# Two fused convolution layers on one core: the second layer's statistics closed in two steps

## The chip, the cores and the metric

The kernel runs on one core of one Trainium2 chip. The core has a matrix engine (PE, TensorE), a vector engine (DVE, VectorE), a scalar engine (ACT, ScalarE), a general engine (POOL, GpSimd) and SyncE (SP), which here only issues DMAs. Every engine runs its own instructions in order, and they wait for one another through semaphores. The metric is the device time of one execution in microseconds (us). Lower is better.

## The reference

The input `x` is 16 images of 256 channels of 128x128 float32 pixels. Two layers follow one another, and each adds its result to its input.

```python
# layer 0: group norm over 32 groups (no scale or shift), then
y  = [inverse Haar of a depthwise conv of one Haar band of channels 0..63, 16 channels per band] ++ [channels 64..255 as they are]
x1 = x + silu(y * scale + shift)              # scale, shift: folded batch norm, per channel
# layer 1: group norm of x1 over its own 32 groups, then a 1x1 convolution
W  = softplus(P) * mask + 1e-3 * eye          # 256 x 256
x2 = x1 + einsum('oi,bihw->bohw', W, (x1 - mean) / sqrt(var + eps))
```

The normalisation of layer 1 is folded into its matrix: each input channel's column of `W` is multiplied by the channel's reciprocal root, the identity is added for the residual, and the means become one bias per output channel. The matrix of an image is therefore known only when the statistics of all of `x1` of that image are complete.

## The kernel before

**Tiling.** The 256 channels are four groups of 64: A = (0, ...), which takes the Haar path, and B, C, D = (1, ...), (2, ...), (3, ...), which do not. An image is cut into 8 positions; a tile holds one group at one position, 128 partitions (64 channels, upper and lower image half) by 1024 pixels. An image is thus 32 tiles ("units"). The list `UNITS` (L78) is the order in which they pass through layer 0. The pixels stay in SBUF in a ring of slots (`xs`).

**What an image's pass does.** DVE takes `bn_stats` of each tile (L569), closes a group's statistics (`statistics`, L605), PE averages them over channels with a small matmul (`group_stats`, L284, L288), and DVE makes scale and shift by a reciprocal root of three Newton steps (`scales`, L612; `rsqrt`, L521). ACT makes the silu of each unit into one of two halves of a PSUM tile (`unit`, L361), DVE adds it to the tile and sums it (`add_unit`, L635), and ACT squares the new tile for the second layer's sum of squares (`square`, L353). POOL does the vertical half of the Haar transform (`vertical`, L475), the 3x3 convolution of a pair of positions (`convolve`, L436, 17 instructions) and its edges; DVE does the horizontal half (`haar`, L573).

**Between two images.** After unit 31 DVE waits until all squares are there, reduces sums and squares of all four groups (`statistics2`, L650), waits for PE's average, takes four roots at once (`weights`, L657), and then writes its part of the matrix `lhs`; ACT writes the other part (`cross`, L388). PE multiplies the averaged means by `W` for the bias (`bias_sums`, L290) and then starts on the image's products. DVE adds the two halves of the bias (`bias_out`, L681) after unit 0 of the next image.

**Second layer.** PE goes through 32 steps `e` per image, each of four groups `g` (L315). One (e, g) is 4 matmul records of the trace. The result of a step is moved from PSUM into `stage` with the bias added, by DVE or ACT (`empty`), and SP stores it. This runs beside the first layer of the next image: period n of the loops holds the products of image n and the first layer of image n+1.

**What sets the order.** Tables written by hand. `EVENTS` (L83) says after which unit DVE closes which statistics (number 4 is the second layer's), `STATS_AT` (L87) at which (e, g) PE takes the average, `OUT_DVE` and `OUT_ACT` (L89) after which unit an engine empties which step, `SQ_AT` (L93) the squares, `HAAR_*` and `BN_*` (L97 to L104) DVE's Haar and statistics of tiles, `V_BEFORE` (L107) which vertical part POOL does ahead of which convolution. SP loads the tiles of later images when PE has finished a position (`LOADS`, L246). Images 1 to 12 run in a loop of three turns with four images each.

**Opening.** SP loads four A tiles, then the parameters and the three weight arrays, then the other tiles. DVE waits for all of them (L539), makes `W` (L540 to L544, with two functions of ACT between), folds the batch norm, and then takes the statistics of B.

## Time and profile before

| | us |
|---|---|
| median of 3 runs | 2312.09 (2306.15 to 2319.34) |
| the profiled execution | 2306.29 |
| its span | 2304.5 |
| busy: PE / DVE / ACT / POOL | 1913.4 / 1907.7 / 1671.6 / 1377.6 |
| DMA | 540.28 MB, mean 234 GB/s |

The span runs from the first instruction to the last; 1.8 us of the execution lie around it. The busy time of an engine is the time in which it runs an instruction, not the time in which it could not do anything else. PE is idle for the first 170 us or so, in which the first image passes through layer 0 alone, and DVE for the last 113 us, in which the last image's products run alone.

### The profile page before, as it was taken

To read this page: it belongs to the slowest core of one execution; us is meant where nothing else is said; L and a number is where in the kernel's file an instruction comes from. 1 tells how busy PE (TensorE), PEld (TensorE's weight loads), DVE (VectorE), ACT (ScalarE), POOL (GpSimd) and SP (SyncE) were. 2 spreads that over 40 slices of the span, in tenths; PEclk is the share of its full clock that TensorE was granted. 3 is DMA by queue.
4 is the path that set the end of the run, shared out by engine and by line. 5 is a ranking of instruction groups with operands and counts; after the bars stand their busy time and mean duration, and the time that the engine had idled before them with its cause. 6 is when DMAs were issued, how large, how long until landed. Compare 5 with 4: busy or idle time off the path is not lost.

```text
span 2304.5 us, 35074 instructions
## 1 busy us (share of the span) xinstructions
PE 1913.4 (83%) x8608; PEld 855.1 (37%) x8608; DVE 1907.7 (83%) x4329; ACT 1671.6 (73%) x2368; POOL 1377.6 (60%) x1574
## 2 busy tenths in 40 slices
PE   0009989898998979889898988989798998989899
PEld 0004434343443434334343433434343443434354
DVE  6878988988889888988899898889888898898600
ACT  1767778777877758778687877868687887868733
POOL 4866667584765647566675856667485666748100
PEclk9999999999998989999999999999999999989999
DMA  7305767676775757777676766767677776767334
GB/s 307 146 0 204 288 221 274 224 274 224 264 286 209 266 201 253 259 256 272 212 284 229 276 236 248 267 214 285 222 260 252 256 279 217 275 225 274 137 146 155
DMA packets 214176, 540.28 MB, mean 234 GB/s; under 512 B 16448, under 2 KB 17344, under 8 KB 213952
## 3 DMA queue, kind: packets, MB, share of 16 engines
q1 hardware_dynamic: 213952, 537.84, 64.8%
q8 instruction: 74, 1.21, 0.2%
q14 instruction: 150, 1.23, 0.2%
HBM read 269.34 MB, written 268.44 MB: 233 GB/s over the span
## 4 chain that ended last, share of the span: by engine, by line
DVE 33%; PE 30%; issue 13%; DMA 11%; ACT 5%; DVEq 3%; POOLq 2%; SPq 2%; POOL 1%; ACTq 0%
PE mm L315 30%; DVE bnst L569 11%; DMA xs<-in_x 10%; DVE xs L639 7%; DVE stage L647 3%; ACT silu L384 3%; DVE sm L531 2%; DVE cpad L580 2%; DVEq L607 2%; POOLq L450 2%; DVE st L608 1%; DVE silu L534 1%; ACT junk L358 1%; SPq L239 1%; POOL lv L451 1%
## 5 line engine op out<-in xcount | busy, mean ns | idle before, releaser
L315 PE MATMUL mm<-xs,lhs 64*128 64x512 f32 x8192 | 1866.0, 611 | 42.2 <-ACT stage L350 20.8
L315 PEld LDWEIGHTS mm<-xs,lhs 64*128 64x128 f32 x8192 | 810.3, 193 | 1026.0 <-issue 894.4
L639 DVE SCALAR_TENSOR_TENSOR xs<-xs,silu 128x1024 f32<-128x1024 f32 x512 | 614.3, 1211 | 89.3 <-ACT silu L384 69.7
L569 DVE BATCH_NORM_STATS2 bnst<-xs 128x6 f32<-128x512 f32 x1024 | 634.1, 680 | 57.7 <-DMA xs<-in_x 56.4
L454 POOL TENSOR_TENSOR u<-u,lv 128x512 f32<-128x512 f32 x512 | 650.7, 1271 | 42.7
L384 ACT ACTIVATE silu<-xs,pas_b,pas_s 128x1024 f32<-128x1024 f32 x384 | 456.2, 1199 | 231.3 <-DVE pas_b L632 165.6
L350 ACT ACTIVATE stage<-mm,bias 128x1024 f32<-128x1024 f32 x347 | 381.7, 1105 | 285.6 <-PE mm L315 256.6
L358 ACT ACTIVATE junk<-xs 128x1024 bf16<-128x1024 f32 x512 | 537.7, 1050 | 59.6 <-DVE xs L639 48.4
L451 POOL TENSOR_SCALAR lv<-cpad,cn 128x512 f32<-128x512 f32 x512 | 354.5, 692 | 89.9 <-issue 89.9
L485 POOL TENSOR_SCALAR lv<-xs,cn 128x512 f32<-128x512 f32 x128 | 89.4, 699 | 379.8 <-DMA xs<-in_x 225.5
L381 ACT ACTIVATE silu<-u,acts 128x256 f32<-128x256 f32 x512 | 258.6, 555 | 35.3 <-DVE xs L639 29.5
L288 PE MATMUL silu<-st,cn 128*128 128x2 f32 (+1 forms) x158 | 34.9, 291 | 279.2 <-DVE st L609 245.7
L647 DVE TENSOR_SCALAR stage<-mm,bias 128x1024 f32<-128x1024 f32 x165 | 211.3, 1281 | 44.9 <-DMA out_x<-stage 23.7
L487 POOL TENSOR_TENSOR lv<-lv,xs 128x512 f32<-128x512 f32 x128 | 163.4, 1277 | 10.7
L451 POOL TENSOR_SCALAR u<-cpad,cn 128x512 f32<-128x512 f32 x64 | 44.3, 692 | 205.1 <-DVE cpad L580 141.5
L580 DVE SCALAR_TENSOR_TENSOR cpad<-lv,cn 64x64 f32<-64x64 f32 (+1 forms) x352 | 148.9, 423 | 11.7 <-POOL lv L487 7.6
L288 PEld LDWEIGHTS silu<-st,cn 128*128 128x128 f32 x158 | 28.0, 222 | 340.5 <-DVE st L609 290.1
L358 ACT ACTIVATION_READ_ACCUMULATOR junk<-xs 128x1 f32 x512 | 95.8, 187 | 0.0
L461 POOL TENSOR_SCALAR u<-u,edge_m 128x8 f32<-128x8 f32 (+2 forms) x224 | 76.2, 352 | 23.5 <-issue 22.3
L531 DVE SCALAR_TENSOR_TENSOR sm<-silu,sm 128x1 f32<-128x1 f32 x396 | 74.2, 219 | 8.5
L396 ACT ACTIVATE lhs<-wt,rs 64x192 f32<-64x192 f32 x96 | 43.4, 452 | 7.3 <-DVE rm L669 4.0
L534 DVE SCALAR_TENSOR_TENSOR silu<-sm,silu 128x1 f32<-128x1 f32 (+1 forms) x226 | 37.3, 165 | 8.9 <-DVE sm L531 1.4
(63 smaller groups left out, 347.0 us busy)
## 6 DMA issues: line engine op xcount, KB each, us to landing
xs<-in_x SPq DMA_DIRECT2D x512, 512.0 KB, 5.1
out_x<-stage SPq DMA_DIRECT2D x512, 512.0 KB, 3.5
stage<-in_P_t SPq DMA_DIRECT2D x1, 256.0 KB, 6.3
stage<-in_mask_t SPq DMA_DIRECT2D x1, 256.0 KB, 6.6
stage<-in_eye_t SPq DMA_DIRECT2D x1, 256.0 KB, 6.8
cn<-in_params SPq DMA_DIRECT2D x1, 111.0 KB, 6.1
```

Of the source, the lines that this page charges most:

```text
L315: last = pe.matmul(mm[m][:, bank * HALF:(bank + 1) * HALF], lhs[lanes, g, out_columns(g, m)], xs[lanes, slot(g, q, wrap), h * HALF:(h + 1) ...
L350: act.activation(stage[:, m, :], mm[m][:, :], ACT.Identity, bias=bias[:, wrap % 2, m:m + 1]).then_inc(emptied[m], 1)
L358: act.activation(junk[:, :], chunk_of(g, q, wrap), ACT.Square, accum_out=squares[:, g, q:q + 1]).then_inc(squared, 1)
L381: last = act.activation(pixels[:, a, c, :, :], u[:, pb % URING, QROWS * j:QROWS * (j + 1), :], ACT.Silu, scale=acts[:, k:k + 1], bias=acts ...
L384: last = act.activation(to, chunk_of(g, q, wrap), ACT.Silu, scale=pas_s[:, g:g + 1], bias=pas_b[:, g:g + 1])
L451: pool.tensor_scalar(dst, c, taps[:, tap:tap + 1], 0.0, ALU.mult, ALU.add).then_inc(prod_done, 1)
L454: last = pool.tensor_tensor(acc, acc, prod, ALU.add)
L487: pool.tensor_tensor(l, l, src[:, 0], ALU.add).then_inc(lv_done, 1)
L569: last = dve.bn_stats(bnst[:, g % 2, 2 * q + h, :], chunk_of(g, q, wrap)[:, h * HALF:(h + 1) * HALF])
L580: return dve.scalar_tensor_tensor(out=cpad[to, pb % CRING, row:row + rows, 1:QW + 1], in0=pairs[of, 1, i:i + rows, :], scalar=sign_h[of, : ...
L639: dve.scalar_tensor_tensor(out=x1, in0=x1, scalar=1.0, in1=silu[:, (i % 2) * CHUNK:(i % 2 + 1) * CHUNK], op0=ALU.mult, op1=ALU.add, accum_ ...
L647: dve.tensor_scalar(stage[:, m, :], mm[m][:, :], bias[:, wrap % 2, m:m + 1], None, ALU.add) \
```

## The change

- The first four events keep their units, the second layer's statistics are closed in two steps: event 4 (groups A, B, C) after unit 27, event 5 (group D) after unit 31. For that `UNITS` is reordered so that all eight D tiles are the last units.
- `statistics2` reduces three groups, or one. `weights` becomes `first_roots` (three roots, at unit 28), `last_root` (one root, after unit 31), and `weights(N, groups)`, which writes DVE's part of the matrix for A, B, C ahead of the last root and for D behind it. ACT's `cross` is called for A, B, C and then for D.
- On PE, the average of event 5 stands at the start of the image's products; then come six products (steps 0 and 1 of groups A, B, C), then `bias_sums`, then the two of group D. `bias_out` on DVE moves ahead of unit 0 of the next image.
- `rsqrt` takes the negative variance and makes its first guess by one multiplication of the bits read as an integer, in place of a shift and a subtraction. `scales` loses one instruction more.
- The parameters are loaded first, then twelve tiles of B and A, then the weight arrays. `W` is made up at unit 22 of the first image; its raw part (L540) follows the first statistics.
- All tables are new. DVE empties 9 steps an image, and ACT 23, where it was 11 and 21. `V_BEFORE` is 4, 6, 8, 8.

```diff
-UNITS = B_ORDER[0:8] + A_ORDER[0:4] + C_ORDER[0:7] + A_ORDER[4:8] + D_ORDER[0:1] + C_ORDER[7:8] + D_ORDER[1:8]
+UNITS = (B_ORDER[0:8] + A_ORDER[0:4] + C_ORDER[0:5] + A_ORDER[4:5] + C_ORDER[5:6] + A_ORDER[5:6] + C_ORDER[6:8] +
+    A_ORDER[6:8] + D_ORDER[0:8])
+FIRST_LOADS = B_ORDER[0:1] + A_ORDER[0:2] + B_ORDER[1:4] + A_ORDER[2:3] + B_ORDER[4:6] + A_ORDER[3:4] + B_ORDER[6:8]
+WEIGHTS_AT = 22
-EVENTS = {3: 0, 10: 2, 21: 3, 29: 1, 31: 4}
+EVENTS = {3: 0, 10: 2, 21: 3, 27: 4, 29: 1, 31: 5}
-STATS_AT = {(4, 0): 0, (12, 0): 2, (22, 3): 3, (30, 0): 1, (31, 0): 4}
+STATS_AT = {(4, 2): 0, (12, 1): 2, (22, 1): 3, (27, 3): 4, (30, 1): 1}
+BEGIN = [(0, 0), (0, 1), (0, 2), (1, 0), (1, 1), (1, 2), (0, 3), (1, 3)]
+LAST_STATS = 0
-OUT_DVE = {3: [2], 6: [5], 8: [8], 14: [13, 14], 17: [17], 18: [18], 19: [19], 23: [23], 28: [27], 30: [29]}
+OUT_DVE = {4: [4], 6: [5], 8: [8], 13: [13], 14: [14], 16: [16], 18: [18], 19: [19], 30: [30]}
...
+SQ_AT = {2: [0], 4: [1, 2, 3, 4], 7: [5, 6], 8: [7], 10: [8, 9], 13: [10, 11, 12], 16: [13, 14], 19: [15, 16],
+    20: [17, 18, 19], 22: [20, 21], 25: [22, 23], 28: [24], 30: [25, 26, 27, 28, 29, 30], 31: [31]}
...
+HAAR_OWN = {0: [4], 7: [5], 8: [6], 11: [7]}
+HAAR_NEXT = {22: [0], 24: [1], 25: [2], 31: [3]}
+BN_A_NEXT = {22: [0, 1], 29: [2], 31: [3]}
...
-V_BEFORE = [3, 5, 8, 8]
+V_BEFORE = [4, 6, 8, 8]
...
+                if multiplies:
+                    for k, (e, g) in enumerate(BEGIN):
+                        if k == LAST_STATS:
+                            group_stats(n, 5, prepares)
+                        if (e, g) == (0, GROUPS - 1):
+                            bias_sums(n)
+                        products(n, wrap, e, g)
...
-                small(chain, dve.tensor_scalar(a, v, eps, floor, ALU.add, ALU.max))
-                dve.tensor_scalar(hv, a, -0.5, None, ALU.mult)
-                small(chain, dve.tensor_scalar(i0.bitcast(I32), a.bitcast(I32), 1, None, ALU.logical_shift_right))
-                small(chain, dve.tensor_scalar(y.bitcast(I32), i0.bitcast(I32), -1.0, float(0x5F3759DF), ALU.mult, ALU.add))
+                small(chain, dve.tensor_scalar(a, negative, eps, -floor, ALU.subtract, ALU.min))
+                dve.tensor_scalar(hv, a, 0.5, None, ALU.mult)
+                small(chain, dve.tensor_scalar(y.bitcast(I32), a.bitcast(I32), -0.5, float(0x5F3759DF - 2 ** 30), ALU.mult, ALU.add))
...
+                    elif event == 5:
+                        statistics2(N, 5, chain)
+                        weights(N, (0, 1, 2))
+                        last_root(N, chain, after)
+                        weights(N, (3,))
+                        bias_out(N, wrap_n, chain)
```

## Rows read from the trace of the kernel before

**Rows 1.** The page, its first part: busy us (share of the span) and instructions.

```profile
PE 1913.4 (83%) x8608; PEld 855.1 (37%) x8608; DVE 1907.7 (83%) x4329; ACT 1671.6 (73%) x2368; POOL 1377.6 (60%) x1574
```

**Rows 2.** Windows: from:to, length, busy by engine, granted clock, DMA share, GB/s.

```profile
178.47:2065.01 1886.54, 1681.51 (x7540) 741.66 (x7538) 1671.21 (x3767) 1445.67 (x2058) 1204.95 (x1372) 0.95 0.70 250
2065.01:2189.93 124.92, 115.12 (x531) 50.97 (x527) 96.14 (x212) 99.79 (x142) 60.20 (x71) 0.97 0.57 207
2189.93:2304.50 114.57, 110.13 (x512) 56.89 (x512) 1.68 (x7) 37.75 (x37) 0.00 (x0) 1.00 0.40 152
```

**Rows 3.** Waits, whole span: engine and line, what for, total us, times, longest.

```profile
DVE xs L639 <- ACT silu L384: 69.7, 59, 4.4
...
DVE bnst L569 <- DMA xs<-in_x: 56.4, 55, 4.1
...
DVE stage L647 <- DMA out_x<-stage: 23.7, 16, 2.7
...
DVE stage L647 <- PE mm L315: 19.7, 25, 2.2
```

**Rows 4.** Timeline between two images (mid-run): start, us, engine, line, [idle before].

```profile
1115.24 1.21 DVE L639 SCALAR_TENSOR_TENSOR xs<-xs,silu 128x1024 f32<-128x1024 f32 x1
...
1117.78 0.18 DVE L654 TENSOR_REDUCE st<-sums 128x4 f32<-128x32 f32 x1 [0.32 <-ACT junk L358]
...
1118.54 0.16 DVE L663 TENSOR_SCALAR gs<-silu 128x4 f32<-128x4 f32 x1 [0.48 <-PE silu L288]
...
1122.36 0.16 DVE L669 TENSOR_TENSOR rm<-gs,rs 128x4 f32<-128x4 f32 x1
...
1122.58 1.06 PE L297 MATMUL silu<-rm,wt 64*128 64x1 f32 x16 [1.30 <-DVE rm L669]
...
1123.60 14.10 PE L315 MATMUL mm<-xs,lhs 64*128 64x512 f32 x64
...
1125.98 1.22 DVE L639 SCALAR_TENSOR_TENSOR xs<-xs,silu 128x1024 f32<-128x1024 f32 x1
```

**Rows 5.** Groups by line and form: count | busy us, mean ns | idle us before them.

```profile
L384 ACT ACTIVATE silu<-xs,pas_b,pas_s 128x1024 f32<-128x1024 f32 x384 | 456.2, 1199 | 231.3 <-DVE pas_b L632 165.6 <-DVE bias L685 40.5 <-DVE xs L639 22.6
L350 ACT ACTIVATE stage<-mm,bias 128x1024 f32<-128x1024 f32 x347 | 381.7, 1105 | 285.6 <-PE mm L315 256.6 <-DMA out_x<-stage 26.5 <-issue 1.6
...
L396 ACT ACTIVATE lhs<-wt,rs 64x192 f32<-64x192 f32 x96 | 43.4, 452 | 7.3 <-DVE rm L669 4.0
...
L527 DVE TENSOR_SCALAR silu<-silu 128x1 int32<-128x1 int32 x64 | 9.9, 155 | 0.0
L617 DVE TENSOR_SCALAR gs<-silu 128x2 f32<-128x2 f32 x64 | 9.7, 151 | 4.4 <-PE silu L288 3.6 <-PE silu L328 0.7
```

**Rows 6.** Timeline of DVE in the first layer, mid-run.

```profile
1144.68 1.22 DVE L639 SCALAR_TENSOR_TENSOR xs<-xs,silu 128x1024 f32<-128x1024 f32 x1 [1.59 <-ACT silu L384]
...
1146.96 1.28 DVE L647 TENSOR_SCALAR stage<-mm,bias 128x1024 f32<-128x1024 f32 x1
1148.16 3.65 DVE L569 BATCH_NORM_STATS2 bnst<-xs 128x6 f32<-128x512 f32 x6
```

**Rows 7.** Timeline of DVE and POOL in the opening and image 0.

```profile
10.95 0.69 DVE L540 SCALAR_TENSOR_TENSOR u<-stage 128x512 f32<-128x512 f32 x1 [10.95 <-DMA stage<-in_eye_t]
...
30.18 0.69 POOL L451 TENSOR_SCALAR u<-cpad,cn 128x512 f32<-128x512 f32 x1 [2.19 <-DVE cpad L580]
...
51.00 2.41 DVE L580 SCALAR_TENSOR_TENSOR cpad<-lv,cn 128x256 f32<-128x256 f32 x3 [4.57 <-POOL lv L487]
...
128.72 1.22 DVE L639 SCALAR_TENSOR_TENSOR xs<-xs,silu 128x1024 f32<-128x1024 f32 x1 [7.24 <-ACT silu L381]
```

**Rows 8.** Timeline of PE, and a window, before the products that start at 1123.60 (columns as above).

```profile
1109.90 0.58 PE L288 MATMUL silu<-st,cn 128*128 128x2 f32 x2 [7.18 <-DVE st L609]
1110.42 6.39 PE L315 MATMUL mm<-xs,lhs 64*128 64x512 f32 x16
...
1108.00:1116.00 8.00, 6.10 (x16) 2.94 (x18) 7.20 (x23) 2.22 (x3) 1.75 (x2) 0.51 0.00 1
```

More of the change, by code:

```diff
@@ L299, in bias_sums, with products @@
                 last.then_inc(bias_mm, 1)
-            def period(n, wrap, products, prepares, after=True):
-                N = n + 1
+            def products(n, wrap, e, g):
+                s, m = e // 2, e % 2
+                q, h = AT[s // 2], s % 2
+                if g == 0 and not (isinstance(n, int) and n * STEPS + s == 0):
+                    pe.wait_ge(emptied[m], n * STEPS + s)
+                if e == 0:
+                    pe.wait_ge(own_ready, n * GROUPS + (g + 1))
+                    pe.wait_ge(cross_ready, n * GROUPS + (g + 1))
+                for lanes, bank in ((low, 0), (high, 1)):
+                    last = pe.matmul(mm[m][:, bank * HALF:(bank + 1) * HALF], lhs[lanes, g, out_columns(g, m)],
+                                     xs[lanes, slot(g, q, wrap), h * HALF:(h + 1) * HALF],
+                                     start=g == 0, stop=g == GROUPS - 1)
+                if g == GROUPS - 1:
+                    last.then_inc(mm_done, 1)
@@ L386, in unit, with cross @@
                 last.then_inc(silu_done, 1)
[L388 to L391 removed]
+            def cross(n, groups):
+                act.wait_ge(rm_ready, n * 2 + (2 if 3 in groups else 1))
+                if 0 in groups and not (isinstance(n, int) and n == 0):
                     act.wait_ge(mm_done, n * EVICTS)
[L393 removed]
+                for g in groups:
                     of, _, rest = home(g)
@@ L671, in weights @@
+            def weights(N, groups):
+                if 0 in groups and not (isinstance(N, int) and N == 0):
                     dve.wait_ge(mm_done, N * EVICTS)
-                for g in range(GROUPS):
+                for g in groups:
                     of, own, rest = home(g)
@@ L702, in period @@
                 if not prepares:
-                    chain[1] = (n - 1) * steps["each"] + steps["first"] + steps["last"]
-                    bias_out(n, wrap, chain)
                     return
```

182 lines of the change are left out of this document (92 added, 90 removed).

## The prediction

> **What bounds the kernel now.** I read the page first, then the windows by stage, then the waits, then the timeline between two images, and last the opening. The page shows DVE and PE equally busy, at 83% each [rows 1], and that says little: PE has nothing to do while the first image passes layer 0, and DVE nothing while the last image is multiplied. The windows say more. From unit 0 of image 1 to unit 0 of image 15 there are 14 periods in 1886.54 us, 134.75 us each; in them DVE is busy 119.4 us, PE 120.1, ACT 103.3 and POOL 86.1 [rows 2]. The last image's 512 matmul records take 110.13 us at full clock [rows 2], 0.86 us for one (e, g) of four records. PE's 120 us a period hold more than these 110, since the granted clock is 0.95 there [rows 2]: PE waits for DVE's statistics near the end of an image (7.18 us in the row of L288), the clock goes to its lower level (0.51 granted is 1.2 of 2.4 GHz), and 16 records that take 3.44 us at full clock take 6.39 [rows 8]. So DVE sets the pace and PE follows it. DVE's 15 us of idle time a period are some 3 us of hand-overs between short instructions and waits: for ACT's silu, for loaded tiles, for the store of a stage half, for PE's result [rows 3]. Those four sum to 169.5 us over the span, of which the last image's pass, where ACT sets the pace, holds some 17 and the first some 6; the rest is some 10 us a period.
>
> **The change on DVE, per period.** Away go two evictions. One is 1.28 us, but the next instruction starts 1.20 us after it [rows 6]: -2.4 us. Each of the four `scales` loses the instruction at L617 and the shift at L527, 0.151 and 0.155 us [rows 5], with 0.04 us of hand-over each (the row of L654 starts at 1117.78, lasts 0.18, and its chain goes on in such steps): 4 x 0.39 = -1.5 us. The new forms (a multiplication of integer bits, a `tensor_scalar` with two pointers) are not in the trace; the nearest rows are 0.15 us and, for a 128x1 with other operands, no more than 0.25, so a period's cost lies between -0.3 and +0.5 of what I take, and I take zero as most rows of that size stand there. To them come two chains for one. The chain of four roots runs from 1118.54 to 1122.52, 3.98 us [rows 4]. With three columns it loses the shift (0.2) and three single-column steps of 0.15: 3.35 us. The last root is about a `scales` after the change, 2.65 us. With a second pair of reductions (0.3) this is 6.3 for 3.98, +2.3 us. Sum of work: -2.4 - 1.5 + 2.3 = **-1.6 us a period**.
>
> **The change between two images.** Before, unit 31's add ends at 1116.45 and the next unit 0's add starts at 1125.98, 9.5 us later [rows 4], and the bias costs 0.3 us right behind it: 9.8. PE begins its products 7.15 us after that add [rows 4]. After, counted from the end of the last add: ACT squares the last tile (1.25), makes silu 0 (1.20), empties step 31 (1.10) and writes A's cross part (0.45) [rows 5], so PE begins at 4.05. It does six products (5.16), then the bias sums (1.06) [rows 4], done at 10.3. DVE has a `bn_stats` pair (1.2, moved here from before unit 31) and a Haar part (1.1), reduces until 2.6, writes three groups of the matrix (of the 3.4 us from 1122.52 to 1125.98 three quarters, 2.5) until 5.1, takes the last root until 7.8, the fourth group until 8.3, and waits for the bias until 10.3. Unit 0 starts at 10.7. This wait of **+2.0 us** is new: `bias_out` stands in DVE's own queue ahead of unit 0, and behind it stand ACT's silu of unit 1 and everything after. What goes is the wait for the squares (0.32), now under the moved `bn_stats`, and the wait for PE's average (0.48) [rows 4], now under the matrix writes: **-0.8 us**. PE's earlier start is worth less than 3.1 us: step 2 must wait until ACT has emptied step 0, behind silu 1, at about 13.1, where PE was there at 14.0 before. It leads by 1 us there and by 2.4 at step 7, where before it also waited for evictions and statistics.
>
> **The waits inside the image.** At unit 5 DVE waits 1.6 us for the silu that its own `scales` of unit 4 held back [rows 6]; now the eviction of step 4 stands in that place: -1.6. At unit 10 it waits about 1.7 us for C tiles whose loads follow PE's step 7 (the largest single part of the 56.4 us of row 2 of [rows 3]); DVE reaches them about 1 us earlier than before, and they land 2.4 earlier: -1.7, at best, and 0 if the loads line up behind stores. PE's results (19.7 us in all) and the stage halves (23.7) [rows 3] are 3.1 us a period over 14; with two evictions fewer on DVE and PE ahead, I take -2.3 of these. Sum of waits with the two above: -1.6 - 1.7 - 2.3 - 0.8 + 2.0 = **-4.4 us**, with ends of -8 (all of these waits gone, PE at full clock, a hand count of the whole image gives a period of 125.0 us) and +3 (the bias wait longer, nothing else gone). Together with the work: -6.0, a period of **128.7 us**; times 14, **-84 us**.
>
> What hides the costs moved elsewhere: ACT gets 2 x 1.1 us more, and two chains to wait for; it is busy 103.3 of 134.75 [rows 2]. At unit 30 it has six squares, one eviction and then silu 31, some 9.8 us after silu 30. DVE meanwhile adds unit 29, takes three `bn_stats` pairs, closes B's statistics, adds, makes the scale and empties step 30, about 11 us. That cover is thin, and if it fails DVE waits at unit 31.
>
> **The opening.** Before, DVE starts at 10.95, when the last of the weight arrays has landed, makes `W` first, and POOL's first convolution starts at 30.18 [rows 7]. DVE then waits 4.57 us at 51.00 for the vertical part that POOL does behind that convolution [rows 7]; the next Haar part, which the second convolution needs, follows unit 0 at 54.6 (51.00 + 2.41 + 1.2). After, the parameters land at about 4, the batch norm is folded by about 10, and the Haar parts 0 to 2 lie between the `bn_stats` until about 17.5. The fourth A tile is the eleventh load, at 1.28 us each about 17, so POOL does the four vertical parts until 19 and starts to convolve there, 11 us earlier. The next vertical part then ends 2 us after the convolution, at 40, the Haar part behind unit 0 begins, 14 us earlier, and the second convolution with it. POOL's chain of convolutions holds DVE again at 128.72 with 7.24 us [rows 7]; it stays ahead by as much, or by 18 as no vertical part stands between the edges and the third. Behind it DVE has to make up `W` (3.1 us) and take the early roots (3.7), and has one unit, one `bn_stats` pair and two `scales` less. I take **-15 us** for unit 0 of image 1, between -9 (POOL held by a later load) and -20.
>
> **The end.** The last period lacks the statistics of B for a next image; ACT sets its pace and empties two steps more, +1 or 2 us. PE starts 4 us earlier, as ACT has no silu there, but spends 1.06 us on the bias inside, and waited long before, so that its clock may be low for the six products. I take **-3 us**, between -5 and +3.
>
> **Sum.** -84 - 15 - 3 = -102 us against the profiled execution of 2306.3, whose span is 2304.5: 2204 us. The median of the three runs is 2312.1, 0.25% above that execution, so the forecast for a median is **2206 us**.
>
> **A rule of the skill against this change.** The trace shows that PE's clock falls to 1.2 GHz after PE has stood idle for 7.18 us and that the work behind takes nearly twice as long [rows 8]. The Trainium skill ("TensorE: Matmul & The Clock Gate", "HAM oscillation — how this bites in real kernels") says the same of idle gaps that recur in a loop: each burst behind one starts at half clock. Here this matters anew, since a burst now stands between the last statistics and the bias that DVE waits for. What that would cost is the second rival.
>
> **The rivals.**
> - *The waits stay* (0.22). Every DVE wait is tied to PE and the loads behind it, and PE resynchronises with DVE at each statistic. Then a period gains the work and little else, 1.2 us: -17 - 15 - 3 = -35, 2277 us. For it: tables for such a chain are only as good as their timing. Against it: PE needs 110 us at full clock and has more slack than DVE.
> - *The bias behind slow products* (0.08), slower. PE waits for B's statistics before step 30 and again for the last statistics. If the clock is at its lower level when it begins, six products last 10.3 us and not 5.2, and DVE's wait for the bias grows from 2.0 to 7.2. With the work (-1.6), the waits of the boundary (-0.8) and none of the others gone, a period costs +4.8: +67 - 18 = +49, 2361 us. It makes the kernel slower from a bias wait of 3.7 us on, if the other waits stay. The last two lie ahead of every image, and the low clock is met at some image starts already; but then usually before them.
> - *All waits clear* (0.15). A period of 125 us: -137 - 18 - 4 = -159, 2153 us.
> - *The change does not do what it says* (0.05): the two-step close costs as much as it saves, and only the opening counts against new stalls at unit 31 of about 1 us: 2305 us.
>
> The forecast itself has 0.50, with its own range of 2170 to 2245.
>
> **How the numbers follow.** Range 2152 to 2280, which leaves out the slower rival, the last one and the outermost of the third. About 0.5% is what a measurement of this kernel can tell from no change. Faster: 0.50 + 0.22 + 0.15 = 0.87; same: 0.05; slower: 0.08.
>
> **What would show it.** Right: 128 to 129.5 us between unit 0 of successive images; DVE waits about 2 us for the bias sums at each image, none at unit 5, under 1 us for tiles at unit 10; unit 0 of image 0 at about 33 us with the wait for POOL behind it, and unit 0 of image 1 at about 163; DVE busy 117.8 us a period. Wrong: a bias wait of over 4 us with a granted clock near 0.5 in the six products; DVE idle at unit 31 for ACT's silu; DMA waits at units 10 and 29 as long as before.

## The result, and the profile after

The kernel with the change takes 2278.26 us (median of 4 runs, 2271.81 to 2283.07) beside 2311.35 us for the kernel before (4 runs, 2306.15 to 2319.34). The ratio is 0.9852 with a 95% interval of 0.9814 to 0.989: faster by 33 us. The prediction had 105 us. The direction is right, the size is a third of the forecast, and the time is that of the first rival (2277 us), in part by luck, as the section behind the experiments says. The profiled execution took 2279.5 us with a span of 2277.7.

The page of the changed kernel, its row of busy times:

```profile
PE 1927.9 (85%) x8640; PEld 847.8 (37%) x8640; DVE 1903.4 (84%) x4363; ACT 1707.1 (75%) x2398; POOL 1377.8 (60%) x1574
```

Against [rows 1], DVE's busy time is 4.3 us less and ACT's 35.5 us more, in a span that is 26.8 us shorter. The windows of the changed kernel, cut at the same events as in [rows 2] with the first image's pass ahead of them (length, busy by engine, granted clock, DMA share, GB/s):

```profile
42.39:170.00 127.61, 11.55 (x54) 7.12 (x56) 113.52 (x266) 80.97 (x125) 88.73 (x100) 1.00 0.20 78
170.00:2039.10 1869.10, 1692.24 (x7562) 740.92 (x7560) 1660.81 (x3796) 1479.05 (x2086) 1204.14 (x1372) 0.96 0.71 253
```

The 14 periods take 1869.10 us where they took 1886.54, so one is 133.51 us and not 134.75. The loss and gain by stretch:

| stretch | before | after | gain | forecast |
|---|---|---|---|---|
| start to unit 0 of image 0 | 53.4 | 42.4 | 11.0 | 20 or so |
| to unit 0 of image 1 | 125.0 | 127.6 | -2.6 | |
| both | 178.5 | 170.0 | 8.5 | 15 |
| 14 periods | 1886.5 | 1869.1 | 17.4 | 84 |
| image 15 to the end | 239.5 | 238.6 | 0.9 | 3 |
| span | 2304.5 | 2277.7 | 26.8 | 102 |

Nearly all that is missing is missing from the periods. I summed DVE's busy time and each of its waits between unit 0 of image 1 and unit 0 of image 15, and divided by 14:

| DVE, us per period | before | after | forecast of the difference |
|---|---|---|---|
| busy | 119.37 | 118.63 | -1.6 |
| waits for ACT's silu | 3.3 | 3.5 | -1.6 |
| for loaded tiles | 3.9 | 2.9 | -1.7 |
| for PE's result and the stage halves | 2.9 | 1.7 | -2.3 |
| between the images (squares, average) | 1.1 | 0 | -0.8 |
| for the bias sums | 0 | 2.3 | +2.0 |
| hand-overs and the turn of the loop | 4.2 | 4.5 | 0 |

The boundary and the bias came about as forecast, the loaded tiles to two thirds. The silu, the busy time and a part of the stage waits did not. One execution of the kernel is not all of them: the first execution of e1 below, the same program, took 2259.7 us, and its trace has 1.6 us a period for the bias sums and 3.2 for silu. The waits of the changed kernel (engine and line, what for, total us, times, longest):

```profile
DVE xs L668 <- ACT silu L405: 74.3, 60, 4.6
...
ACT stage L367 <- DMA out_x<-stage: 53.2, 51, 2.2
...
DVE bnst L600 <- DMA xs<-in_x: 42.4, 53, 2.8
...
DVE pt L732 <- PE silu L307: 38.0, 16, 5.1
...
DVE stage L676 <- DMA out_x<-stage: 10.0, 13, 1.3
```

And one row of the same view of the kernel before, not shown ahead of the prediction:

```profile
ACT stage L350 <- DMA out_x<-stage: 26.5, 20, 3.3
```

Beside [rows 3]: DVE's wait for a stage half fell from 23.7 to 10.0 us, and ACT's rose from 26.5 to 53.2. The wait went with the evictions to the engine that now has them; the prediction took it off DVE and put it nowhere. DVE's wait for silu is 74.3 us and was 69.7. At unit 5 most of it has gone, as forecast; it has come up at others. ACT's timeline around units 10 to 14 of a period in the middle of the run shows how (start, us, engine, line, count, [idle before]):

```profile
1137.77 1.11 ACT L367 ACTIVATE stage<-mm,bias 128x1024 f32<-128x1024 f32 x1 [0.81 <-DMA out_x<-stage]
...
1141.88 1.11 ACT L367 ACTIVATE stage<-mm,bias 128x1024 f32<-128x1024 f32 x1 [1.07 <-DMA out_x<-stage]
1149.79 1.11 ACT L367 ACTIVATE stage<-mm,bias 128x1024 f32<-128x1024 f32 x1 [6.80 <-PE mm L321]
1150.80 2.33 ACT L405 ACTIVATE silu<-xs,pas_b,pas_s 128x1024 f32<-128x1024 f32 x2
1153.07 1.04 ACT L375 ACTIVATE junk<-xs 128x1024 bf16<-128x1024 f32 x1
...
1154.23 1.06 ACT L375 ACTIVATE junk<-xs 128x1024 bf16<-128x1024 f32 x1
...
1155.41 1.06 ACT L375 ACTIVATE junk<-xs 128x1024 bf16<-128x1024 f32 x1
...
1156.47 2.32 ACT L405 ACTIVATE silu<-xs,pas_b,pas_s 128x1024 f32<-128x1024 f32 x2
```

ACT stands 6.80 us in front of the eviction of step 12, since `OUT_ACT` puts steps 11 and 12 both after unit 11 and PE has not done step 12. Behind it in ACT's queue stand the silu of units 12 and 13, then three squares that `SQ_AT` puts at unit 13, then the silu of unit 14. DVE and PE in the same stretch, DVE first:

```profile
1140.54 3.66 DVE L600 BATCH_NORM_STATS2 bnst<-xs 128x6 f32<-128x512 f32 x6 [2.79 <-DMA xs<-in_x]
...
1144.91 0.38 DVE L640 SCALAR_TENSOR_TENSOR st<-st 128x1 f32<-128x1 f32 x1
...
1152.04 1.22 DVE L668 SCALAR_TENSOR_TENSOR xs<-xs,silu 128x1024 f32<-128x1024 f32 x1 [0.85 <-ACT silu L405]
...
1157.69 1.22 DVE L668 SCALAR_TENSOR_TENSOR xs<-xs,silu 128x1024 f32<-128x1024 f32 x1 [2.09 <-ACT silu L405]
```

```profile
1145.35 0.58 PE L298 MATMUL silu<-st,cn 128*128 128x2 f32 x2 [2.92 <-DVE st L640]
1145.86 5.49 PE L321 MATMUL mm<-xs,lhs 64*128 64x512 f32 x12
```

So DVE waits for a tile (2.79), closes C's statistics late (event 2, after unit 10), PE waits for them (2.92), ACT waits for PE (6.80), and DVE pays again at units 12 (0.85) and 14 (2.09). PE is slow here too: the window of its products behind the wait, in the columns of the windows above, has a granted clock of 0.50.

```profile
1145.86:1149.70 3.84, 3.84 (x11) 1.77 (x12) 3.44 (x17) 0.00 (x0) 3.42 (x4) 0.50 0.53 208
```

ACT waits there for eight records, which at full clock take 1.7 us and here twice that, so that some 1.7 of its 6.80 us are the clock's (an estimate from these rows). The clock is low at this place in 8 of the 14 periods. The rest is the order of four queues. Averaged over the 14 periods, the silu wait at unit 5 fell from 2.0 to 0.5 us and that at unit 23 from 0.6 to nothing; it rose at unit 14 from 0.6 to 1.9, at unit 3 from 0.1 to 0.5 and at unit 12 from nothing to 0.5.

The stretch between two images, DVE, PE and POOL in three fences:

```profile
1090.77 0.16 DVE L685 TENSOR_REDUCE st<-sums 128x1 f32<-128x8 f32 x1
...
1095.92 0.59 DVE L714 TENSOR_TENSOR rm<-gs,rs 128x1 f32<-128x1 f32 x1
1096.55 1.50 DVE L725 SCALAR_TENSOR_TENSOR lhs<-wt,rs,cn 64x64 f32<-64x64 f32 x2
1100.32 0.16 DVE L732 COPY pt<-silu 128x2 f32<-128x2 f32 x1 [2.28 <-PE silu L307]
...
1100.65 1.22 DVE L668 SCALAR_TENSOR_TENSOR xs<-xs,silu 128x1024 f32<-128x1024 f32 x1
```

```profile
1082.31 0.38 PE L298 MATMUL silu<-st,cn 128*128 128x2 f32 x2 [4.35 <-DVE st L640]
...
1091.06 0.38 PE L298 MATMUL silu<-st,cn 128*128 128x2 f32 x2 [1.22 <-DVE st L687]
1092.37 7.12 PE L321 MATMUL mm<-xs,lhs 64*128 64x512 f32 x24 [0.93 <-ACT lhs L417]
1099.32 0.95 PE L307 MATMUL silu<-rm,wt 64*128 64x1 f32 x16
```

```profile
1095.82 0.69 POOL L509 TENSOR_SCALAR lv<-xs,cn 128x512 f32<-128x512 f32 x1
1096.59 1.36 POOL L511 TENSOR_TENSOR lv<-lv,xs 128x512 f32<-128x512 f32 x1
```

The order of [rows 4] has turned as the prediction said: PE begins before the last root and DVE waits for the bias sums, 2.28 us here. The six products took 7 us, not 5.16, and the granted clock says why. Here are the windows of the six products of three images, this one first:

```profile
1092.37:1099.32 6.95, 6.95 (x24) 3.03 (x26) 5.19 (x19) 2.23 (x5) 3.99 (x4) 0.75 0.86 323
1227.66:1232.91 5.25, 5.25 (x24) 2.42 (x26) 4.58 (x19) 2.23 (x5) 3.18 (x4) 1.00 1.02 380
827.85:836.14 8.29, 8.29 (x26) 3.50 (x27) 4.17 (x9) 2.23 (x5) 3.91 (x4) 0.63 0.61 214
```

DVE waited for the bias sums 2.28, 0.20 and 4.85 us in them. At full clock the six products take the forecast time. In this execution they met the lower level in 11 of the 15 images after the first, in that of e1 which took 2259.7 us in 4. In the image shown the clock was low behind the 4.35 us wait for B's statistics, back at full from 1086.6, and low again from 1093.4, after PE had waited 1.22 and 0.93 us. The mechanism of the second rival is thus there, but mostly at a third of its price: 1.7 us and not 5.1. DVE's own part also ran longer: L714 took 0.59 us and two instructions of L725 1.50. POOL's rows say why: L714 starts at 1095.92 within POOL's L509 and ends at 1096.51, as that does; L725 starts at 1096.55 and POOL's next at 1096.59. The last section comes back to it.

### The profile page after: what moved, and what is told of

It reads as the page before. It is cut to its first block, busy times and chain, and to the rows that moved or that the text cites. A ratio compares the mean times of both kernels' runs of the same rounds, so it can differ in the third digit from the quotient of the medians.

```text
span 2277.7 us, 35305 instructions
## 1 busy us (share of the span) xinstructions
PE 1927.9 (85%) x8640; PEld 847.8 (37%) x8640; DVE 1903.4 (84%) x4363; ACT 1707.1 (75%) x2398; POOL 1377.8 (60%) x1574
## 3 DMA queue, kind: packets, MB, share of 16 engines
q14 instruction: 153, 1.25, 0.2%
## 4 chain that ended last, share of the span: by engine, by line
PE 28%; DVE 23%; DMA 16%; issue 13%; ACT 12%; DVEq 2%; POOLq 2%; ACTq 1%; SPq 1%; POOL 1%
PE mm L321 27%; DMA xs<-in_x 9%; DVE bnst L600 8%; DMA out_x<-stage 7%; DVE xs L668 6%; ACT stage L367 4%; ACT silu L405 4%; ACT junk L375 4%; DVE stage L676 2%; DVE cpad L611 2%; DVEq L638 1%; POOLq L474 1%; DVE st L639 1%; DVE sm L554 1%; PE silu L298 1%
## 5 line engine op out<-in xcount | busy, mean ns | idle before, releaser
L321 PEld LDWEIGHTS mm<-xs,lhs 64*128 64x128 f32 x8192 | 799.4, 193 | 1053.1 <-issue 870.4
L668 DVE SCALAR_TENSOR_TENSOR xs<-xs,silu 128x1024 f32<-128x1024 f32 x512 | 615.8, 1214 | 86.7 <-ACT silu L405 74.3
L600 DVE BATCH_NORM_STATS2 bnst<-xs 128x6 f32<-128x512 f32 x1024 | 633.8, 680 | 43.2 <-DMA xs<-in_x 42.4
L367 ACT ACTIVATE stage<-mm,bias 128x1024 f32<-128x1024 f32 x377 | 414.5, 1105 | 293.6 <-PE mm L321 236.8
L509 POOL TENSOR_SCALAR lv<-xs,cn 128x512 f32<-128x512 f32 x128 | 89.7, 701 | 400.5 <-DMA xs<-in_x 243.0
L298 PE MATMUL silu<-st,cn 128*128 128x2 f32 (+1 forms) x190 | 40.4, 282 | 260.2 <-DVE st L640 201.8
L676 DVE TENSOR_SCALAR stage<-mm,bias 128x1024 f32<-128x1024 f32 x135 | 173.0, 1281 | 26.6 <-PE mm L321 16.3
L611 DVE SCALAR_TENSOR_TENSOR cpad<-lv,cn 64x64 f32<-64x64 f32 (+1 forms) x352 | 144.0, 409 | 8.4 <-POOL u L478 4.8
L554 DVE SCALAR_TENSOR_TENSOR sm<-silu,sm 128x1 f32<-128x1 f32 x396 | 78.8, 221 | 12.7 <-DVE silu L557 2.7
L725 DVE SCALAR_TENSOR_TENSOR lhs<-wt,rs,cn 64x64 f32<-64x64 f32 x128 | 51.5, 402 | 2.4
## 6 DMA issues: line engine op xcount, KB each, us to landing
stage<-in_eye_t SPq DMA_DIRECT2D x1, 256.0 KB, 13.9
```

The costliest lines, as they stand in the source:

```text
L321: last = pe.matmul(mm[m][:, bank * HALF:(bank + 1) * HALF], lhs[lanes, g, out_columns(g, m)], xs[lanes, slot(g, q, wrap), h * HALF:(h + 1) ...
L367: act.activation(stage[:, m, :], mm[m][:, :], ACT.Identity, bias=bias[:, wrap % 2, m:m + 1]).then_inc(emptied[m], 1)
L600: last = dve.bn_stats(bnst[:, g % 2, 2 * q + h, :], chunk_of(g, q, wrap)[:, h * HALF:(h + 1) * HALF])
L611: return dve.scalar_tensor_tensor(out=cpad[to, pb % CRING, row:row + rows, 1:QW + 1], in0=pairs[of, 1, i:i + rows, :], scalar=sign_h[of, : ...
L668: dve.scalar_tensor_tensor(out=x1, in0=x1, scalar=1.0, in1=silu[:, (i % 2) * CHUNK:(i % 2 + 1) * CHUNK], op0=ALU.mult, op1=ALU.add, accum_ ...
L676: dve.tensor_scalar(stage[:, m, :], mm[m][:, :], bias[:, wrap % 2, m:m + 1], None, ALU.add) \
```

## The experiments

Each ratio is against the kernel before, measured beside it on the same chip. "Against the changed kernel" is the difference of two such ratios times 2311 us, with e1's 0.9857 for the changed kernel; from the intervals such a difference is uncertain by 6 to 10 us, for e6 by 13.

### The changed kernel again

The same program, as the zero point of the next three.

> The changed kernel itself, as the measure for the other runs of this chip. Expected: a ratio of 0.985 to before, 2278 us, periods of 133.5 us between the first units of successive images.

Measured: 2274.98 us, 0.9857 [0.9838, 0.9877]. The result stands.

### The bias sums: later, or their sums sooner

`bias_out` behind unit 0's add, so that only unit 1's eviction and what is behind it needs the bias:

```diff
                     event, before = EVENTS.get(i), EVENTS.get(i - 1)
+                    if i == 0 and products:
+                        bias_out(n, wrap, chain)
...
                         weights(N, (3,))
-                        bias_out(N, wrap_n, chain)
```

> The changed kernel with the two bias instructions of DVE behind unit 0's add of the next image again, as before the change. Theory 1 (DVE sets the pace, and its new wait for the bias costs what it lasts): unit 0's add, 1.14 us, fills part of the 2.3 us wait, so a period becomes 1.1 us shorter, 14 to 16 us in all, about 2263 us. Theory 2 (the pace comes from elsewhere, PE or the loads; DVE's waits only move): the wait shrinks but another grows by as much, 2276 to 2280 us.

PE's bias sums after four products in place of six:

```diff
-BEGIN = [(0, 0), (0, 1), (0, 2), (1, 0), (1, 1), (1, 2), (0, 3), (1, 3)]
+BEGIN = [(0, 0), (0, 1), (0, 2), (0, 3), (1, 0), (1, 1), (1, 2), (1, 3)]
```

> The changed kernel with the bias sums on PE behind three products instead of six (order of steps 0 and 1: groups A, B, C of step 0, bias, D of step 0, then step 1). PE then waits about 1 us for the last root, and the bias is ready about 1.5 us earlier. Theory 1 (DVE sets the pace): 1.5 us a period less, about 2257 us. Theory 2 (PE sets the pace): PE loses 1 us a period, 2278 to 2292 us.

Measured: 0.9847 [0.982, 0.9874] and 0.9852 [0.9827, 0.9877], no change from e1. DVE's wait for the bias went from 2.3 us a period to 1.0 and 0.4, and the wait for silu from 3.5 to 4.7 in both. Beside e1's own trace (1.6 and 3.2) the rise is 1.5 us. The new wait, which the prediction priced as a cost, is worth nothing that these medians can tell: DVE that comes earlier waits for ACT.

### ACT's order spread

The two places in ACT's queue that the timeline above points to:

```diff
-SQ_AT = {... 13: [10, 11, 12], 16: [13, 14], ...
+SQ_AT = {... 13: [10], 14: [11], 15: [12], 16: [13, 14], ...
-OUT_ACT = {... 11: [11, 12], 16: [15], ...
+OUT_ACT = {... 11: [11], 12: [12], 16: [15], ...
```

> The changed kernel with ACT's three squares of unit 13 spread over units 13, 14 and 15, and the eviction of step 12 moved from behind unit 11 to behind unit 12. Theory 1 (the new waits of DVE for silus 12 and 14, 2.5 us a period, come from ACT's own queue: it waits 5 us at unit 11 for PE's step 12, and then has three squares ahead of silu 14): the wait at unit 14 falls from 1.9 us to under 0.7, about 1.5 us a period, about 2257 us. Theory 2 (ACT is only late because PE is): the wait moves to another unit, 2274 to 2280 us.

Measured: 2259.32 us, 0.9811 [0.9783, 0.9838]: 11 us less than the changed kernel, uncertain by 8. Waits of this kernel:

```profile
ACT silu L405 <- DVE pas_b L661: 97.6, 31, 8.3
...
DVE bnst L600 <- DMA xs<-in_x: 57.0, 58, 2.7
...
DVE xs L668 <- ACT silu L405: 42.5, 49, 4.6
```

The silu wait fell by 32 us (74.3 to 42.5; it is 68.2 in e1's trace), and the wait for tiles rose by 15 (42.4 to 57.0). Two tables, and no engine's work, were changed. ACT is not freed by it: its silus now wait 97.6 us for the scale that DVE makes, 13.9 before the edit, where the eviction of step 12 had stood in front of them.

### Less and more work on DVE, in both kernels

Two Newton steps in place of three in every reciprocal root, then four, in the changed kernel; then two in the kernel before.

```diff
-                for step in range(3):
+                for step in range(2):
```

> The changed kernel with two Newton steps in each reciprocal root instead of three: the third step is left out. This takes DVE work away and nothing else: about 0.43 us for each of five one-wide or last roots and 0.65 for the early three-wide one, 2.8 us a period. It asks what a microsecond of DVE is worth. Theory 1 (DVE sets the pace): 2.8 us a period less, 40 us in all, about 2235 us. Theory 2 (the pace comes from elsewhere): DVE's waits for loads and silus grow by most of it, 2260 to 2275 us.

> The changed kernel with four Newton steps in each root instead of three: 2.8 us more work of DVE in each period. With two steps, 2.8 us less, the time did not move by more than 6 us. Theory 3 (a ring through ACT, PE, stores and loads sets the period; DVE has slack in it both ways): 2275 to 2285 us, DVE's waits shrink. Theory 4 (DVE is in the ring and added work counts, only removed work is taken up by the next link): 14 x 2 us or more slower, 2300 to 2318 us.

> The kernel before the change with two Newton steps instead of three: the third step is left out, 4 x 0.43 + 0.8 = 2.5 us less DVE work a period. It asks whether DVE set the pace before the change, as the forecast had it. If it did: 2.5 us a period less, 35 us in all, 2274 us. If not, as in the changed kernel: 2300 to 2308 us.

| | DVE busy, page | time | ratio |
|---|---|---|---|
| changed, 2 steps | 1878.9, -24.5 | -6 us | 0.9829 [0.9792, 0.9866] |
| changed, 4 steps | 1937.3, +33.9 | +6 us | 0.9881 [0.9856, 0.9905] |
| before, 2 steps | 1868.3, -39.4 | -28 us | 0.9878 [0.985, 0.9906] |

This is the test of the prediction's premise. In the kernel before, a microsecond less on DVE gave 0.7 us (0.5 to 0.9 by the intervals): DVE did set the pace there. In the changed kernel it gives 0.25 us, and one more costs 0.2; each of the two alone is uncertain by 0.2 to 0.4, but between two and four steps lie 12 us for 58 us of work, 0.2 with an interval of 0 to 0.4. The silu wait of the changed kernel with two steps:

```profile
DVE xs L668 <- ACT silu L405: 86.6, 66, 4.6
```

It rose by 12.3 us as DVE's work fell by 24.5, and the wait for tiles by 8.5: DVE arrives earlier and waits longer. In the kernel before the silu wait rose by 5.6 us (69.7 to 75.3) for 39.4 us less work.

### Less work on ACT, in both kernels

ACT squares only half of each tile, twice weighted, first in the changed kernel and then in the kernel before.

```diff
-                act.activation(junk[:, :], chunk_of(g, q, wrap), ACT.Square,
+                act.activation(junk[:, 0:HALF], chunk_of(g, q, wrap)[:, 0:HALF], ACT.Square, scale=2.0 ** 0.5,
```

> The changed kernel with ACT squaring only half of each tile, scaled up by two: the second half is left out of the sum of squares. This takes 32 times 0.43 us, 13.6 us, from ACT in each period and nothing from another engine. It asks whether ACT, with 105.8 of 133.5 us busy, holds the kernel through its own queue. If ACT's order is what makes DVE wait for silus (3.5 us a period): 3 us a period or more less, 2225 to 2240 us. If it only hands on PE's lateness: 2265 to 2278 us.

> The kernel before the change with ACT squaring only half of each tile, scaled up by two; the second half is left out of the sum of squares. In the changed kernel this gained 42 us. Theory 5 (the change moved the bound from DVE to ACT's queue): before, where 2.5 us of DVE work were worth 30 us, ACT's 13.6 us a period are worth less than after, 2285 to 2305 us. Theory 6 (ACT held both kernels alike): 2260 to 2272 us.

Measured: 2232.72 us, 0.9669 [0.963, 0.9709], so -43 us in the changed kernel; 2300.46 us, 0.9972 [0.9954, 0.999], so -6.5 us in the kernel before. The dose is the same, 210 and 215 us of ACT's busy time (1707.1 to 1497.1 on the page, and 1671.6 to 1456.1). A microsecond on ACT was worth 0.03 before the change and is worth 0.2 after it, a difference far beyond the intervals. The silu wait in the two kernels:

```profile
DVE xs L668 <- ACT silu L405: 34.9, 37, 2.4
```

```profile
DVE xs L639 <- ACT silu L384: 67.5, 59, 4.4
```

In the changed kernel it halves, from 74.3; in the kernel before it stays, 67.5 for 69.7. Rows of nearly the same size (69.7 and 74.3 us) thus had different causes: less work on ACT shortens the one and not the other. That DVE's own lateness made the one before is argued from L384's row in [rows 5], 165.6 us of waiting for DVE's scale, and not tested.

### The clock behind B's statistics

Eight matmuls (16 records) whose result is overwritten, ahead of step 30, in whose middle PE waits for B's statistics:

```diff
+                        if multiplies and prepares and (e, g) == (30, 0):
+                            pe.wait_ge(emptied[0], n * STEPS + 15)
+                            for again in range(WARM):
+                                for lanes, bank in ((low, 0), (high, 1)):
+                                    pe.matmul(mm[0][...], lhs[lanes, 0, ...], xs[...], start=True, stop=True)
```

> The changed kernel with 4 extra product pairs a period on PE just before step 30, results overwritten: they fill 3.4 us of the 4.4 us that PE waits there for B's statistics, so that the granted clock should not fall to 0.5. It asks whether the slow clock behind that wait is what holds the kernel. If it is: steps 30 and 31 take 3.4 us each again instead of up to 6.4, the mean clock in the periods rises from 0.96 to 0.98 or more, and the time falls by 1 to 3 us a period, 2235 to 2262 us. If it is not: 2272 to 2285 us with the higher clock.

Measured: 2264.97 us, 0.9801 [0.9749, 0.9852], 13 us less, though the interval touches that of e1. PE's wait for B's statistics in the image shown above, 4.35 us there:

```profile
1082.89 0.38 PE L299 MATMUL silu<-st,cn 128*128 128x2 f32 x2 [0.90 <-DVE st L647]
```

The window over the 14 periods:

```profile
171.10:2025.60 1854.50, 1709.52 (x7786) 748.65 (x7784) 1659.43 (x3795) 1479.62 (x2086) 1204.38 (x1372) 0.98 0.72 255
```

The granted clock is 0.98, from 0.96. The Trainium skill ("TensorE: Matmul & The Clock Gate", "HAM oscillation — how this bites in real kernels") has gaps that recur make each burst behind them start cold. The clock here agrees in part: 0.98 for 0.96 with the gap filled, but not every burst behind a wait is slow: the six products of the changed kernel met the lower level in 11 of 15 images and full clock in 4. The edit does not reach those: in this kernel's trace it is 10 of 15. The price of the clock behind B's statistics is 0.6%, with an interval from nothing to 1.1%; what the low clock in the six products and behind C's statistics costs, no run separates.

### Half of every store, in both kernels

Each stage half is stored only in its first half, to halve what the stores put into the DMA queues ahead of the loads.

```diff
-sp.dma_start(out_d[n, ..., m * P:(m + 1) * P], stage[:, m, :].rearrange("p (l x) -> p l x", l=2))
+sp.dma_start(out_d[n, ..., m * P:(m + 1) * P, 0:1], stage[:, m, 0:HALF].rearrange("p (l x) -> p l x", l=1))
```

> The changed kernel with only the first half of each stage half stored: half of the output is left out, 134 MB of 540 MB of DMA traffic. It asks what the loads and stores that queue behind one another cost: DVE waits 2.8 us a period for loaded tiles and 0.7 for stores, ACT about 3 us for stores. Theory 1 (these waits are real delays on the path): 3 to 5 us a period less, 2205 to 2235 us. Theory 2 (they are slack of a pace set elsewhere): under 1 us a period, 2262 to 2275 us.

> The kernel before the change with only the first half of each stage half stored, as in the run of the changed kernel with half stores (2215.6 us, ratio 0.961): half of the output is left out. It asks whether the change's missing gain went into stores and loads that queue behind one another. Theory A (the change would bring what was forecast, but the queueing of stores and loads takes it back): the kernel before has little of it to lose, so it gains less than the changed one, 2285 to 2300 us, and the change is worth 70 to 85 us with half stores. Theory B (stores and loads slow both kernels alike, and the gain is missing for another reason): it gains as much as the changed one, 2245 to 2260 us, and the change is worth 30 to 45 us.

Measured: 2215.64 us, 0.961 [0.9573, 0.9647], and for the kernel before 2253.59 us, 0.977 [0.9751, 0.9789]. This half of the stores, 134 of 540 MB, costs both kernels alike, -57 us here and -53 us there. The change still brings 38 us between these two, about the 33 of the whole kernels. That the missing gain went into stores and loads that queue behind one another falls by this: with half of the stores gone it does not come back.

### The old opening

The changed kernel with the loads, the place of `W` and its raw part as before, and all else as changed.

```diff
+            for q in range(4):
+                load(0, q, 0, 0)
             sp.dma_start(cn[:, :], params).then_inc(params_in, 16)
-            for item in FIRST_LOADS:
-                load(*item, 0, 0)
...
             dve.wait_ge(params_in, 16)
+            raw_weights()
+            made_weights(chain)
...
-                    if first and i == WEIGHTS_AT:
-                        made_weights(chain)
```

> The changed kernel with the opening of the kernel before: four A tiles loaded first, then the parameters and the weight arrays, then the other tiles, and W made up by DVE before anything else. It asks what of the 33 us comes from the opening. If the traces' difference at unit 0 of image 1 (170.0 against 178.5) is the opening's alone: 8 us slower, 2284 us. If W at unit 22 costs there what it saves at the start: 2 us slower, 2278 us.

Measured: 2289.48 us, 0.9912 [0.9889, 0.9935]; unit 0 of image 1 is at 178.5 us, as in the kernel before. The new opening is worth 8.5 us by the trace and 13 by the medians, within the error of each other. The rest of the change gives 0.9912 without it, -20 us.

### Loads one step earlier

```diff
-LOADS_AT = (1, 1, 0, 2)
+LOADS_AT = (2, 0, 0, 2)
```

> The changed kernel with SP's loads placed two ahead of the store of every fourth step and two ahead of the next one, instead of two, one, one. Total traffic is the same; only its order changes. If DVE's wait for tiles (2.8 us a period) holds the kernel: that wait shrinks by 1 us or more and the time by 10 us or more, 2262 us. If the wait for stores behind loads holds it (ACT waits 53 us for stores over the span): the second store queues behind one load more, 1.3 us, and the time grows, 2282 to 2300 us.

Measured: 2258.01 us, 0.978 [0.976, 0.98], 18 us less. Of four steps the first now issues two loads and the second none. The wait for tiles per period fell from 2.9 to 2.1 us, those for bias and silu barely moved. ACT's wait for a stage half more than doubled, from 53.2 us, and the time fell all the same:

```profile
ACT stage L367 <- DMA out_x<-stage: 116.1, 62, 3.8
```

So the total of that wait is no measure of what it costs.

### Together

e2, e4 and e6 in one kernel; the same with the earlier loads; that with two Newton steps; and e4 with two Newton steps.

> The changed kernel with three of the edits at once: squares spread and step 12 emptied later, bias behind unit 0 on DVE, and 4 overwritten product pairs on PE before step 30. If each of the three takes another delay away, their gains add: 11 + 1 + 10 us, 2253 us or less. If they are parts of one ring, in which the slowest link decides: no better than the best of them, 2258 to 2265 us.

> The changed kernel with the squares spread, step 12 emptied later, the bias behind unit 0, 4 overwritten product pairs before step 30, and the loads two and two ahead of the stores. Expected if the last edit adds to the first three: 35 us and 18 us below the changed kernel, 2225 us; if they overlap in part 2232 to 2240 us; if the extra wait for stores eats it, 2245 us.

> The same kernel with two Newton steps: the third step is left out. It asks whether DVE sets the pace once ACT's order, the slow clock, the bias wait and the order of loads are eased. If it does: 2.8 us a period less, 39 us below the same kernel with three steps. If the ring of loads still holds it: under 10 us.

> The changed kernel with the squares spread and step 12 emptied later, and with two Newton steps (the third step is left out). With the squares as the change has them, two steps gained 3 to 6 us. Theory 5 (ACT's order at units 11 to 13 is the link that hides DVE's work): now they gain 20 us or more on top of the spread's 11, 2240 us or less. Otherwise under 8 us on top, 2252 to 2262 us.

| | median | ratio | against the changed kernel |
|---|---|---|---|
| e11: e2 + e4 + e6 | 2240.66 | 0.9704 [0.9687, 0.9721] | -35 |
| e15: and e12 | 2236.68 | 0.9678 [0.9654, 0.9702] | -41 |
| e16: and 2 steps | 2221.64 | 0.9626 [0.9605, 0.9648] | -53 |
| e18: e4 + 2 steps | 2254.45 | 0.9771 [0.9739, 0.9803] | -20 |

e11's three edits alone gave 2, 11 and 13; together 35, so they add, within the error. The earlier loads, 18 us alone, bring some 6 on top, within the error. **e15 beats both kernels**: 2236.68 us, 3.2% under the kernel before. Its periods:

```profile
166.60:1997.70 1831.10, 1706.33 (x7792) 740.54 (x7790) 1659.61 (x3794) 1470.71 (x2087) 1204.69 (x1372) 0.99 0.72 258
```

A period is 130.8 us with the busy time of DVE as in the changed kernel, 1659.61 for 1660.81. The gain came from waits and the clock, not from work taken off an engine. None of these edits was tried in the kernel before, so how much of the 41 us is what the change failed to bring, and how much both kernels had to give, is open. With ACT's order mended, two Newton steps give 12 us (e16 against e15, uncertain by 7) and 9 (e18 against e4, uncertain by 10). Per microsecond of DVE's busy time that is 0.36 and 0.32, between e5 and e14. The two forecasts for a DVE that has its full worth back, 39 and 20 us, did not come about; whether it has regained a part, the intervals do not decide.

## Why the prediction was right and wrong

**"DVE sets the pace and PE follows it"** is the step that failed, in its use for the changed kernel. It was true of the kernel before (e14). The prediction then took the changed kernel's period to be DVE's work plus what is left of DVE's present waits, and struck waits out singly: each was treated as DVE's own time, with no engine behind it that would hold DVE elsewhere. A period of 128.7 us was forecast and 133.5 measured. The change moves two evictions, with the wait of each for a store, to ACT, at places in ACT's queue ahead of silus. e8 against e17 shows that ACT's load, which cost next to nothing before, now costs some seven times as much; in e2, e3 and e5 the time taken off DVE comes back, in good part as a wait for silu. ACT's queue is not the whole of it: spreading it (e4) gave 11 us of the 67 that the periods lack, and the order of the loads (e12, 18 us) and the clock behind a wait (e6, 13 us) each gave as much. No run takes work off PE, so what PE's own work is worth is not known.

**"ACT is busy 103.3 of 134.75"** stood as the cover for this. It is an average, and the timeline shows a queue that stands 6.80 us for PE and then has 8 us of work in one piece up to the silu that DVE adds at unit 14. I walked ACT's queue for unit 30, which held, and not for units 11 to 14, which did not. Walking all 32 units of `OUT_ACT` and `SQ_AT` against PE's steps would have found it.

**The waits, -4.4 forecast, -0.7 measured** (from the table of the period; hand-overs took another 0.3 back). Unit 5 gave 1.5 for 1.6, and unit 23 another 0.6, but units 14, 12 and 3 took 2.3 more. At unit 10 there is still 1.6 us: the gain on loaded tiles, 1.0, lies at other units. The stage halves and PE's result gave 1.3 of 2.3 on DVE, and 27 us of store waits appeared on ACT; what these cost is not shown (e12). The boundary gave 1.1 (0.8 forecast), the bias wait is 2.3 (2.0 forecast). At the two images at which the loop turns it was 4.8 and 5.1, beyond the 3.7 from which the second rival would decide; at the 14 others it lay between 0.2 and 3.0.

**The work, -1.6 forecast, -0.74 measured.** The removed instructions went as counted. What was not counted is that some of DVE's instructions that remain stretch beside POOL. The rows of three lines of the changed kernel (count | busy us, mean ns):

```profile
L725 DVE SCALAR_TENSOR_TENSOR lhs<-wt,rs,cn 64x64 f32<-64x64 f32 x128 | 51.5, 402 | 2.4
...
L714 DVE TENSOR_TENSOR rm<-gs,rs 128x1 f32<-128x1 f32 x16 | 6.0, 378 | 1.1 <-DVE rs L557 0.7
L703 DVE TENSOR_TENSOR rm<-gs,rs 128x3 f32<-128x3 f32 x16 | 5.0, 315 | 0.6
```

and of the kernel before:

```profile
L677 DVE SCALAR_TENSOR_TENSOR lhs<-wt,rs,cn 64x64 f32<-64x64 f32 x128 | 42.1, 329 | 2.4
...
L669 DVE TENSOR_TENSOR rm<-gs,rs 128x4 f32<-128x4 f32 x16 | 2.6, 162 | 0.6
```

Of L725's instructions 18 took 0.54 us or more (14 of L677's), and all of these ended within 90 ns after an instruction of POOL. The same 128 writes of the matrix take 9.4 us more, and two products of 16 instructions each take 11.0 where one took 2.6 and would have taken 5. Together some 15 us over the span, 0.9 a period: the whole of the missing work.

**The opening, 15 forecast, 8.5 measured.** POOL's first convolution starts at 21.10, forecast 19 and before 30.18 [rows 7]. But unit 0 of image 0 is at 42.39 and not at 33. DVE's timeline:

```profile
39.89 2.47 DVE L611 SCALAR_TENSOR_TENSOR cpad<-lv,cn 128x256 f32<-128x256 f32 x3 [4.84 <-POOL u L478]
42.39 1.22 DVE L668 SCALAR_TENSOR_TENSOR xs<-xs,silu 128x1024 f32<-128x1024 f32 x1
```

The Haar part of position 3, which stands ahead of unit 0, waits for the convolution of the first pair (L620, `conv_done`), whatever `V_BEFORE` says of vertical parts. It stood in the code before too, and the row at 51.00 in [rows 7] named only POOL's vertical part as the later of the two. I read the wait from the row and not from the code. From unit 0 to image 1 the first pass takes 2.6 us more, as `W` and the early roots now lie in it.

**The rivals.** The first, that the waits stay, gave 2277 us. Its period is right in size (-1.2, measured -1.25), though the work gave only 0.74 of it. Its opening and end, 15 and 3 us like the forecast's, were too large by 6.5 and 2.1, and the two traces differ by 26.8 us where it has 35: that the medians differ by 33 is in part luck. Its reason is half right: it said that PE and the loads tie DVE's waits, and it was ACT's queue with them. The second came about in its mechanism, a low clock in the six products, in most images, but reached the wait of 3.7 us from which it would decide only at the two of the loop's turn (mean clock 0.63 and 0.68). The last two fall.

**What stays open.** What single edits are worth under some 7 us, e2 and e3 among them; what the low clock in the six products costs; how the 67 us that the periods lack divide among ACT's order, the loads' order, the clock and POOL; whether e4, e6 and e12 would have helped the kernel before as much.

## What to carry to other kernels

Busy time does not say what a microsecond of an engine is worth; take some work off each engine (a Newton step, half of the squares) in both versions and divide what comes back by what went: 0.7 and 0.03 for DVE and ACT before, 0.25 and 0.2 after. A program whose executions differ by 1% needs several of them for that, and waits are best compared with more than one trace of each version. When work moves to an engine with slack on average, walk that engine's queue unit by unit, with the waits that travel with the moved work. A wait that is to be struck out must be followed to the next instruction that needs the same late engine; if there is one nearby, the wait moves and the time stays.

## What the runs showed of the hardware

**Some of DVE's instructions wait for POOL, inside their busy time.** L640 multiplies two columns of SBUF, 128x1, 64 times in the run. In the changed kernel 24 of them took 219 to 242 ns, and 40 took 304 to 1285; all 40 ended within 40 ns after the end of an instruction of POOL. So did 30 of 30 in the kernel before, and all long ones of L703 (9) and L714 (10), which have two tensors of SBUF as input. The roots' short instructions with an operand in PSUM (L557, 165 ns) never stretched. The Trainium skill ("GPSIMD Engine Reference", "1. Specifications") says that GpSimd shares SBUF interfaces with VectorE, with contention for DVE instructions with two SBUF inputs. The traces agree and show what it comes to here: DVE's instruction stands until POOL's current one is done, up to 1.3 us for 0.22 us of work. The 24 short ones met no instruction of POOL that was still running 0.24 us after their start, except ones that began after them. It also returns part of a saving. With two Newton steps the instructions removed from L554 and L557 were 42 us of busy time, and DVE's busy time fell by 24.5; the row of L703 in that kernel:

```profile
L703 DVE TENSOR_TENSOR rm<-gs,rs 128x3 f32<-128x3 f32 x16 | 10.0, 624 | 0.6
```

was 315 ns on the mean with three steps, and 161 ns where POOL was idle.

**A few overwritten matmuls in a wait of 4 us** lift the mean granted clock of the periods from 0.96 to 0.98, and with e15's other edits it is 0.99. They keep the clock up behind the wait they fill, not behind the next one. With the stores halved the two kernels gain 2.3 and 2.5%, so that this quarter of the DMA traffic, at a share of 0.71 in the periods, costs some 55 us in either.
